# New issue orders, new PSUM banks and one period less in a hand-scheduled four-layer DiT kernel

## The chip, the cores and the metric

The kernel runs on one core of one Trainium2 chip. The metric is the device time of one execution in microseconds (us). The time of a kernel is the median of its runs.

## The reference, cut to what matters

An input of 16 batches of 128 tokens and 144 channels goes through four transformer blocks, one after the other. A vector of 144 numbers for each batch conditions every block: silu of it, times a matrix, gives six rows (shift, scale and gate, once for the attention and once for the MLP). The blocks differ in their norms and in whether q and k are normalised.

```python
mod = silu(c) @ w_ada + b_ada                    # six rows of 144 for each batch
h = norm(x) * (1 + scale_msa) + shift_msa
q, k, v = split(h @ w_qkv + b_qkv)               # 16 heads of 9
...                                              # layers 1 and 3 normalise q and k here
o = softmax(q @ k.T / 3) @ v
x = x + gate_msa * (o @ w_proj + b_proj)
h2 = norm(x) * (1 + scale_mlp) + shift_mlp
x = x + gate_mlp * (gelu(h2 @ w_fc1 + b_fc1) @ w_fc2 + b_fc2)
```

Layers 1 and 3 are the "normed" ones. Layer 3 also has a gain and a bias on the normalised q and k.

## The kernel before, in words

The work is cut into 64 batches (4 layers of 16), numbered b, and 32 pairs of batches, numbered p. The attention of a batch and the MLP of a pair are chains of small steps, each of them a helper of one engine that returns at once where its batch or pair does not exist. Every engine has one loop over a counter t (TensorE L773, ScalarE L955, VectorE L1355, GpSimd L1620, the DMA queue of SyncE L372). One turn of the loop is called a period: it calls every helper once for each of two batches or one pair, each at its own distance behind t. So the loops are a software pipeline written out by hand, and the order of the calls in a loop is the order in which the engine issues. An engine takes its instructions strictly in that order; semaphores tie the engines together.

The path of a batch through the helpers, with the engine:

- `modulate1` and, in layers 0 and 2, `modulate2` (VectorE, L1105): the normalised input times scale. In layers 1 and 3 GpSimd does the rest in `scale1` and `shift1` (L1438). `split1` to `split4` (GpSimd) cut the last 16 channels into three bf16 parts.
- `hT` (TensorE, L604) transposes, `copy_hA` and `copy_hB` (ScalarE) evict, `qkv_mm` multiplies.
- `copy_v` (ScalarE, L846) evicts v. In layers 1 and 3 `copy_qk`, `squares`, `square_sums`, the steps `guard` to `halley` (VectorE), `gain_root` (GpSimd, L1480, layer 1), `normalised` (VectorE, L1216), and `gain` and `bias` (GpSimd, L1488, layer 3) normalise q and k.
- `first_part` (ScalarE, L866), `remainder` (VectorE), `second_part` (ScalarE, L880), `first_slots` (VectorE) and `third_part` (GpSimd) lay the bf16 parts of q and k into a tile named stack. `stack_rows` (SyncE, L325) transposes that tile with a DMA into qkT.
- `query_scores` (TensorE, L634), `maxima` (VectorE, L1241, four of them of 0.6 us each), `max1` to `max4` (GpSimd), `mT_tr`, `copy_mT`, `maxima_rows` (SyncE, L338): the row maxima, which go into qkT as further rows.
- `key_scores` (TensorE, L657), `exps` (ScalarE, four), `values` (TensorE, L672), `copy_oT`, `ob`, `sums`, `divided`, `oT_tr`, `copy_otA`, `copy_otB`, `proj`, `gate` (VectorE, L1278), `add1` (GpSimd, L1549).

The path of a pair: `stats2`, `moments2`, `variance2`, `root2`, `modulate2_1`, `modulate2_2`, in the normed layers `scale2` and `shift2` (GpSimd, L1567), `split2_1` to `split2_4`, `h2T`, `copy_h2A`, `copy_h2B`, then `fc1` in five chunks (TensorE, L742), `gelu` in three (ScalarE, L942, with a table load before them at L936 and after them), `fc2` (TensorE, L757), `gate2` (VectorE, L1323), `add2`. `stats1`, `moments1`, `variance1` and `root1` make the statistics that `modulate1` of the same batches in the next layer needs.

PSUM has eight banks, and the constants L62 to L72 give each user its banks, for even and odd batches. A user may write a bank only when its former user's result has been read. The helpers `..._after` (L491 to L602) hold these waits: each gives a list of earlier readers, latest first, and TensorE waits for the first of the list that exists. Some of the waits that matter below: `f2_after` (L596) before chunk 4 of `fc1`, `w_after` (L600) before `fc2`, `hT_after`, `s23_after`, `k01_after` and `pj_after`.

The SyncE queue also loads modulation rows (432 KB each, broadcast to 128 partitions) for a later pair or layer (`next_mod1`, `next_mod2`, and `first_loads` for the first layer), weights, and it stores the result. `WS_AT` (L60) names the periods in which VectorE splits the small weight matrices of a layer in four steps (`split_weights`, L1022), at the end of its loop. `first_statistics` (L1060) and `first_root` (L1429) for the other batches of the input also stand at the end of their loops, in the first three periods.

In the loop of VectorE before, `modulate1(2 * t)` is the last of the ordered calls of period t, ahead of `split_weights` and `first_statistics`, and `modulate1(2 * t - 1)` is the third call.

Of the kernel before, what the change touches and what calls it, by code (L numbers as in the profile page):

```python
# [36 lines left out]
NP = L * PAIRS  # L37
# [22 lines left out]
WS_AT = (0, 3, 12, 20)  # L60
WA_AT = 24
HT_BANK = 2, 1  # L62
QKV_BANK = 0, 1
MT_BANK = 5, 6
AV_BANK = 7, 4
OB_BANK = 7, 6
OT_BANK = 3, 6
PJ_BANK = 2, 2
S_BANK = (6, 2, 3, 5), (4, 7, 3, 2)
K_BANK = (3, 2, 7, 5), (3, 4, 5, 6)  # L70
T2_BANK, W_BANK = 6, 4
F_BANK = 5, 6, 7  # L72


def build(nc, x_in, cT, wcat, wlast, masks, wproj, w2cat, aff, qkaff, ident, out):
    scratch = nc.dram_tensor("mod_scratch", (B, L, ACOLS), F32, kind="Internal").ap()
    ctx = ExitStack()
    with ctx:
# [202 lines left out]
        def _(sp):  # L281
# [90 lines left out]
            for t in range(NP + 11):  # L372
                stack_rows(2 * t - 5)
                next_mod1(t - 5)
                maxima_rows(2 * t - 6)
                next_mod2(t - 7)
                stack_rows(2 * t - 4)
                maxima_rows(2 * t - 5)
                first_loads(t)
                next_weights(t - 8)  # L380
                if t in (WS_AT[1] + 3, WS_AT[2] + 3):
                    next_ws(2 if t == WS_AT[1] + 3 else 3)
                result(t - 8)
# [4 lines left out]
        def _(pe):  # L388
# [102 lines left out]
            def hT_after(b):  # L491
                if b % 2 == 0:
                    after((pj_read, b - 7), (s1_read, b - 4), (k1_read, b - 6), (s3_read, b - 5),
                          (pj_read, b - 8), (hT_read, b - 2))
# [9 lines left out]
            def s01_after(b):  # L504
                if b % 2 == 0:
                    after((oT_read, b - 3), (mT_read, b - 1), (f1_read, b // 2 - 4), (ob_read, b - 3),
                          (T2_read, b // 2 - 4), (k3_read, b - 3), (s0_read, b - 2))
                    after((k1_read, b - 2), (s3_read, b - 1), (pj_read, b - 4), (hT_read, b + 2),
                          (pj_read, b - 5), (s1_read, b - 2))
                else:  # L510
                    after((av_read, b - 2), (k1_read, b - 2), (w_read, b // 2 - 4), (s0_read, b - 2))
                    after((ob_read, b - 3), (av_read, b - 3), (k2_read, b - 3), (f2_read, b // 2 - 4),
                          (s1_read, b - 2))

            def s23_after(b):
                if b % 2 == 0:
                    after((k0_read, b - 2), (s2_read, b - 1), (oT_read, b - 4), (k0_read, b - 3),
                          (s2_read, b - 2))
                    after((k3_read, b - 2), (f0_read, b // 2 - 4), (mT_read, b - 2), (k2_read, b - 3),
                          (s3_read, b - 2))  # L520
                else:
                    after((oT_read, b - 3), (k0_read, b - 2), (s2_read, b - 1), (k0_read, b - 3),
# [1232 lines left out]
```

## Time and profile before

| | us |
|---|---|
| Runs of the kernel | 604.11, 606.71, 608.62 |
| Median of the runs | 606.71 |
| The profiled execution | 605.08 |
| Its span, first to last instruction | 603.3 |
| Busy: TensorE, VectorE, ScalarE, GpSimd | 546.8, 471.7, 455.8, 394.2 |

The span and all rows of the trace are of the one profiled execution; 1.78 us of its own time lie around the span. Busy time of an engine is the time in which an instruction of it ran. A row of the timeline gives the start, the length, the engine, the line, the operation, the tiles and, in brackets, how long the engine had been idle and who ended the wait. Instructions of one line that follow each other are merged into one row.

### The profile page before, as it was taken

Reading aid. Unit: us, or ns where it says so; the run is one execution under the profiler, and the core shown is the slowest. Engines: PE = TensorE matmul, PEld = TensorE weight load, DVE = VectorE, ACT = ScalarE, POOL = GpSimd, SP = SyncE. Lnnn points to the kernel's source line nnn. Section 1 sums busy time; section 2 is a strip of 40 time slices with the busy share of each in tenths; the row PEclk is TensorE's granted clock in tenths of the full one; section 3 lists DMA queues with packets and bytes.
Section 4 is the critical chain, followed back from the end, with each engine's and each line's share of the span. In section 5 each row is a group of like instructions: output and inputs, shape, how many; then the busy total and the mean of one; then the engine's idle time right before and its main releaser. Section 6 shows DMA issues by size and latency. Waiting matters only on the chain.

```text
span 603.3 us, 19683 instructions
## 1 busy us (share of the span) xinstructions
PE 546.8 (91%) x6304; PEld 380.6 (63%) x6304; DVE 471.7 (78%) x1447; ACT 455.8 (76%) x1127; POOL 394.2 (65%) x1100
## 2 busy tenths in 40 slices
PE   6456689999999999999999999999999999999987
PEld 1123346677767766667676677777667666666765
DVE  2645556777999999999888888887989999989531
ACT  1024447878989998889788888878888988888764
POOL 3243334557677778777766655566888899997542
PEclk7855877999999999999999999999999999999999
DMA  8845487775554475384544455495344333333210
GB/s 228 278 61 128 109 180 181 171 176 145 150 114 114 131 133 131 99 209 122 126 117 110 111 131 133 133 194 137 108 122 108 97 90 81 74 72 82 49 32 30
DMA packets 162554, 75.35 MB, mean 125 GB/s; under 512 B 138634, under 2 KB 160266, under 8 KB 162454
## 3 DMA queue, kind: packets, MB, share of 16 engines
q1 hardware_dynamic: 160630, 71.92, 49.2%
q10 hardware_dynamic: 1824, 2.19, 1.2%
q8 instruction: 53, 0.87, 0.6%
q14 instruction: 47, 0.39, 0.2%
HBM read 38.34 MB, written 1.40 MB: 66 GB/s over the span
## 4 chain that ended last, share of the span: by engine, by line
PE 30%; DVE 27%; POOL 15%; issue 12%; DMA 9%; ACT 4%; SPq 1%; DVEq 1%; POOLq 0%; ACTq 0%
DVE mx L1247 11%; DMA qkT<-stack 6%; PE bank L768 5%; PE bank L685 5%; PE bank L631 3%; PE bank L754 3%; PE bank L645 2%; PE bank L668 2%; PE bank L721 2%; DVE stack L1239 1%; POOL x L1549 1%; POOL qy L1493 1%; PE bank L613 1%; POOL bs L1477 1%; POOL qy L1499 1%
## 5 line engine op out<-in xcount | busy, mean ns | idle before, releaser
L1247 DVE TENSOR_REDUCE mx<-bank 128x4 f32<-128x512 f32 x256 | 161.1, 680 | 16.1 <-PE bank L645 16.1
L900 ACT ACTIVATE e<-bank 128x512 f32<-128x512 f32 x256 | 146.7, 602 | 14.4 <-PE bank L668 13.6
L1508 POOL TENSOR_TENSOR stack<-rem,stack 128x144 bf16<-128x144 f32 x128 | 57.2, 458 | 73.7 <-ACT stack L886 73.7
L768 PE MATMUL bank<-w,gT 128*128 128x144 f32 (+1 forms) x640 | 103.0, 293 | 0.6 <-DVE mx L1247 0.6
L754 PE MATMUL bank<-h2A,wa 128*128 128x256 f32 x320 | 97.4, 394 | 6.5 <-DVE mx L1247 4.6
L768 PEld LDWEIGHTS bank<-w,gT 128*128 128x128 f32 (+1 forms) x640 | 86.5, 190 | 12.7 <-DVE mx L1247 8.8
L685 PE MATMUL bank<-e,v 128*32 128x128 f32 x2048 | 84.3, 283 | 4.0 <-ACT e L900 2.4
L685 PEld LDWEIGHTS bank<-e,v 128*32 128x32 f32 x2048 | 50.0, 110 | 34.4 <-issue 24.7
L631 PE MATMUL bank<-wa,hA 128*128 128x432 f32 x128 | 67.8, 614 | 3.3 <-DVE rem L1146 1.9
L754 PEld LDWEIGHTS bank<-h2A,wa 128*128 128x128 f32 x320 | 48.3, 189 | 21.9 <-DVE mx L1247 10.0
L886 ACT CAST stack<-rem 128x576 bf16<-128x576 f32 x64 | 49.0, 766 | 8.6 <-DVE rem L1146 7.0
L952 ACT ACTIVATE gT<-bank 128x512 f32<-128x512 f32 (+1 forms) x96 | 49.7, 520 | 5.5 <-PE bank L755 5.2
L645 PE MATMUL bank<-qkT 60*128 60x128 bf16 x1024 | 44.4, 226 | 9.4 <-DMA qkT<-stack 9.4
L668 PE MATMUL bank<-qkT 63*128 63x128 bf16 x1024 | 46.3, 221 | 5.1 <-issue 3.1
L645 PEld LDWEIGHTS bank<-qkT 60*128 60x128 bf16 x1024 | 31.4, 98 | 28.2 <-issue 13.7
L907 ACT COPY oT<-bank 128x256 f32<-128x256 f32 x64 | 23.8, 372 | 30.4 <-PE bank L685 30.4
L668 PEld LDWEIGHTS bank<-qkT 63*128 63x128 bf16 x1024 | 29.9, 95 | 24.4 <-issue 18.5
L755 PE MATMUL bank<-h2B,ws 99*128 99x256 bf16 x160 | 43.8, 274 | 0.0
L1459 POOL TENSOR_TENSOR bs<-hs,zeros 128x48 bf16<-128x48 f32 x64 | 18.8, 293 | 37.2 <-DVE hs L1131 35.7
L1278 DVE TENSOR_TENSOR gated<-bank,mod 128x144 f32<-128x144 f32 x64 | 19.4, 303 | 28.7 <-PE bank L722 28.7
L936 ACT ACT_TABLE_LOAD x32 | 41.1, 1283 | 0.6
L940 ACT ACT_TABLE_LOAD x31 | 39.8, 1283 | 0.6
(143 smaller groups left out, 1289.2 us busy)
## 6 DMA issues: line engine op xcount, KB each, us to landing
mod<-mod_scratch SPq DMA_DIRECT2D x60, 432.0 KB, 4.0
wa<-in_wcat SPq DMA_DIRECT2D x4, 576.0 KB, 5.9
qkT<-mT SPq DMA_DIRECT2D x128, 6.0 KB
mod<-in_wcat SPq DMA_DIRECT2D x4, 432.0 KB, 6.8
mod<-mod_scratch ACTq DMA_DIRECT2D x4, 432.0 KB, 6.0
ws_raw<-in_wlast SPq DMA_DIRECT2D x4, 414.6 KB
w<-in_w2cat SPq DMA_DIRECT2D x4, 360.0 KB, 6.3
out_x<-x SPq DMA_DIRECT2D x8, 144.0 KB, 1.9
```

The source lines that it names most:

```text
L631: pe.matmul(dst, hA[:, par, :], wa[:, w, QKV:QKV + 3 * C], start=True, stop=False)
L645: mm = pe.matmul(bank[S_BANK[par][2 * h + half]][:, a * T:(a + 1) * T], qT[r, u, i, :], kT[r, u, i, :], start=True, stop=True)
L668: mm = pe.matmul(bank[K_BANK[par][2 * h + half]][:, a * T:(a + 1) * T], kT[r, u, i, :], qT[r, u, i, :], start=True, stop=True)
L685: mm = pe.matmul(bank[AV_BANK[par]][VW * a:VW * (a + 1), h * T:(h + 1) * T], v_flat[:, at_head:at_head + VW], e[:, par, g * GRP + a, :], s ...
L754: pe.matmul(dst, wa[:, w, cols], h2A[:, par, :], start=True, stop=False)
L755: pe.matmul(dst, ws[:, w, cols], h2B[:, par, :], start=False, stop=True).then_inc(fc1_pe[c], 1)
L768: mm = pe.matmul(bank[W_BANK][:, u * C:(u + 1) * C], gT[0:k, par, c, u * T:(u + 1) * T], w2[0:k, w, c, :], start=(c == 0), stop=(c == FC - 1))
L886: act.copy(dst, src).then_inc(x2_rdy, 1)
L900: act.activation(e[:, par, g * GRP:(g + 1) * GRP, :], bank[K_BANK[par][g]][:], ACT.Exp, scale=float(D) ** -0.5).then_inc(e_rdy[g], 1)
L952: act.activation(gT[0:m, p % 2, cs, :], bank[F_BANK[k]][0:m, 0:width], ACT.Gelu_apprx_tanh if p < 2 * PAIRS else ACT.Gelu).then_inc(gelu_r ...
L1247: dve.tensor_reduce(mx[:, par, g * GRP:(g + 1) * GRP], bank[S_BANK[par][g]][:].rearrange("p (h k) -> p h k", k=T), AX_X, ALU.max).then_inc ...
L1508: pool.tensor_tensor(slots[:, of, k, 0:D], heads(rem[:, par, :])[:, of, :], slots[:, of, 3, 0:D], ALU.subtract).then_inc((x3q_rdy, x3k_rdy ...
```

## The change

All loops make one period less (`NP + 8` to `NP + 7`, on SyncE `NP + 11` to `NP + 10`), and every helper's distance behind t is smaller by one; at the seam some calls move from the end of one turn to the start of the next or back. `WS_AT` and `WA_AT` move by one with it. `first_loads`, `first_statistics` and `first_root` keep their t. Within the loops some calls change places, most PSUM banks change, and the lists of readers follow the banks. No instruction is added or taken out, and none changes its shape.

```diff
-WS_AT = (0, 3, 12, 20)
-WA_AT = 24
-HT_BANK = 2, 1
+WS_AT = (0, 2, 11, 19)
+WA_AT = 23
+HT_BANK = 6, 1
-MT_BANK = 5, 6
+MT_BANK = 5, 4
-OT_BANK = 3, 6
-PJ_BANK = 2, 2
-S_BANK = (6, 2, 3, 5), (4, 7, 3, 2)
-K_BANK = (3, 2, 7, 5), (3, 4, 5, 6)
-T2_BANK, W_BANK = 6, 4
-F_BANK = 5, 6, 7
+OT_BANK = 2, 6
+PJ_BANK = 3, 3
+S_BANK = (4, 2, 5, 3), (4, 7, 3, 2)
+K_BANK = (2, 7, 6, 3), (6, 4, 2, 5)
+T2_BANK, W_BANK = 7, 5
+F_BANK = 5, 6, 5
...
             def f2_after(p):
-                after((s1_read, 2 * p + 7), (ob_read, 2 * p + 4), (av_read, 2 * p + 4), (k2_read, 2 * p + 4),
-                      (f2_read, p - 1))
+                after((f0_read, p), (mT_read, 2 * p + 6), (k3_read, 2 * p + 5), (s2_read, 2 * p + 6),
+                      (w_read, p - 1), (f2_read, p - 1))
             def w_after(p):
-                after((s0_read, 2 * p + 7), (av_read, 2 * p + 5), (k1_read, 2 * p + 5), (w_read, p - 1))
+                after((f2_read, p), (f0_read, p), (mT_read, 2 * p + 6), (k3_read, 2 * p + 5),
+                      (s2_read, 2 * p + 6), (w_read, p - 1))
             def s23_after(b):
                 if b % 2 == 0:
...
+                    after((w_read, b // 2 - 4), (f2_read, b // 2 - 4), (f0_read, b // 2 - 4), (mT_read, b - 2),
+                          (k3_read, b - 3), (s2_read, b - 2))
```

SyncE:

```diff
-            for t in range(NP + 11):
-                stack_rows(2 * t - 5)
-                next_mod1(t - 5)
-                maxima_rows(2 * t - 6)
-                next_mod2(t - 7)
-                stack_rows(2 * t - 4)
-                maxima_rows(2 * t - 5)
+            for t in range(NP + 10):
+                next_mod2(t - 6)
+                stack_rows(2 * t - 3)
+                next_mod1(t - 4)
+                maxima_rows(2 * t - 4)
+                stack_rows(2 * t - 2)
+                maxima_rows(2 * t - 3)
                 first_loads(t)
-                next_weights(t - 8)
+                next_weights(t - 6)
```

The other engines, where the order itself changes; calls that keep their place among their neighbours are left out. TensorE:

```diff
+                key_scores(2 * t - 5, 0)
+                key_scores(2 * t - 5, 1)
+                ob(2 * t - 6)
+                proj(2 * t - 7)
+                hT(2 * t)
+                values(2 * t - 5, 0)
...
+                key_scores(2 * t - 4, 1)
+                key_scores(2 * t - 4, 0)
```

ScalarE:

```diff
+                first_part(2 * t - 2)
+                copy_v(2 * t - 1)
+                gelu(t - 5, 0)
+                second_part(2 * t - 2)
+                first_part(2 * t - 1)
+                gelu(t - 5, 1)
+                gelu(t - 5, 2)
```

VectorE:

```diff
+                modulate1(2 * t)
+                stats1(t - 7, 1)
+                moments2(2 * t - 8)
+                modulate2(2 * t)
+                gate2(t - 6)
+                modulate2_2(t - 5, 0)
+                modulate1(2 * t + 1)
+                maxima(2 * t - 4, 0)
...
+                halley(t - 1, 3)
+                stats1(t - 7, 0)
+                normalised(2 * t - 2)
...
+                first_slots(2 * t - 1)
+                variance1(t - 7)
...
+                square_sums(2 * t)
+                add2(t - 6)
```

GpSimd:

```diff
+                shift2(t - 5)
+                scale1(2 * t)
+                shift1(2 * t)
...
+                max4(2 * t - 4)
+                shift1(2 * t + 1)
+                split1(2 * t + 1)
+                gain_root(t - 1)
+                add1(2 * t - 7)
+                split2(2 * t + 1)
+                gain(2 * t - 2)
+                bias(2 * t - 2)
+                gain(2 * t - 1)
+                split3(2 * t + 1)
+                bias(2 * t - 1)
```

Before, the same places read: TensorE `key_scores(odd, 0)`, `proj`, `ob`, `key_scores(odd, 1)`, `values`, `hT`, and `key_scores(even, 0)` ahead of `(even, 1)`; ScalarE `first_part`, `gelu 0`, `second_part`, `first_part`, `gelu 1`, `copy_v`, `gelu 2`; VectorE `square_sums`, `modulate1(even)`, end of the turn, `modulate2_2`, `first_slots(odd)`, `modulate1(odd)`, `gate2`, `modulate2(even)`, `maxima`; GpSimd `scale1`, `shift1`, `shift2` at the head, and `max4`, `add1`, `shift1`, `gain_root`, `split1`, `split2`, `gain`, `bias`, `gain`, `bias`, `split3` behind.

## Rows read from the trace of the kernel before

**Rows 1.** Windows: stretch, length, busy (count) of PE, PEld, DVE, ACT, POOL; clock, DMA, GB/s.

```profile
102.38:215.65 113.27, 111.22 (x1366) 80.98 (x1366) 98.66 (x312) 99.41 (x248) 74.79 (x229) 1.00 0.60 145
215.65:284.85 69.20, 65.25 (x783) 46.16 (x782) 66.00 (x212) 59.76 (x148) 54.62 (x145) 1.00 0.57 140
284.85:430.56 145.71, 142.54 (x1758) 103.58 (x1757) 121.83 (x362) 121.80 (x301) 93.46 (x289) 1.00 0.53 130
430.56:533.21 102.65, 97.54 (x1171) 69.09 (x1171) 94.57 (x295) 88.58 (x223) 93.28 (x234) 1.00 0.39 96
533.21:565.80 32.59, 29.93 (x380) 21.71 (x379) 25.52 (x70) 27.17 (x63) 23.88 (x57) 1.00 0.33 77
```

**Rows 2.** ScalarE timeline: the GELU table load of pair 0.

```profile
102.38 1.28 ACT L936 ACT_TABLE_LOAD   x1
```

**Rows 3.** VectorE, GpSimd and TensorE timeline, 24 to 29 us.

```profile
24.07 0.37 DVE L1119 SCALAR_TENSOR_TENSOR hs<-x,mv,mod 128x144 f32<-128x144 f32 x1 [0.29 <-DMA mod<-mod_scratch]
...
26.11 0.64 DVE L1131 SCALAR_TENSOR_TENSOR hs<-hs,rstd,mod 128x144 f32<-128x144 f32 x2
...
26.05 1.01 POOL L1432 TENSOR_TENSOR rstd<-var,half_neg 128x4 f32<-128x4 f32 x1 [8.25 <-DVE var L1072]
...
27.03 0.28 POOL L1459 TENSOR_TENSOR bs<-hs,zeros 128x48 bf16<-128x48 f32 x1
...
28.49 0.45 PE L613 MATMUL bank<-idf,hs 128*128 128x128 f32 x1 [6.90 <-POOL bs L1477]
```

**Rows 4.** SyncE's queue and TensorE, 41 to 51 us.

```profile
41.58 1.07 SPq L247 DMA_DIRECT2D mod<-mod_scratch  x2
...
42.82 5.09 SPq L335 DMA_TRANSPOSE qkT<-stack  x1
...
49.95 1.03 PE L645 MATMUL bank<-qkT 60*128 60x128 bf16 x16 [1.37 <-DMA qkT<-stack]
```

**Rows 5.** GpSimd's add1 and VectorE's normalised in one period of layer 1.

```profile
249.15 0.57 POOL L1549 TENSOR_TENSOR x<-x,gated 128x144 f32<-128x144 f32 x1
...
250.51 0.92 DVE L1227 TENSOR_TENSOR qy<-qkv,qrs 128x288 f32<-128x288 f32 x2 [0.45 <-POOL qrs L1486]
```

**Rows 6.** VectorE's split_weights and GpSimd's scale1, layer 1.

```profile
224.59 1.32 DVE L1025 SCALAR_TENSOR_TENSOR ws_tmp<-ws_part,part_mask,ws_raw 99x1072 f32<-99x1072 bf16 x1
...
224.75 1.75 POOL L1443 TENSOR_TENSOR hs<-hs,mod 128x144 f32<-128x144 f32 x1 [0.17 <-DVE hs L1121]
```

**Rows 7.** GpSimd and VectorE where scale2, modulate1 and scale1 meet, layer 3.

```profile
524.48 0.80 POOL L1565 TENSOR_TENSOR hs<-hs,mod 128x288 f32<-128x288 f32 x1
...
524.53 0.83 DVE L1123 TENSOR_SCALAR hs<-x,mv,rstd 128x144 f32<-128x144 f32 x1
...
525.44 0.50 POOL L1443 TENSOR_TENSOR hs<-hs,mod 128x144 f32<-128x144 f32 x1 [0.17 <-DVE hs L1123]
...
439.13 0.34 DVE L1123 TENSOR_SCALAR hs<-x,mv,rstd 128x144 f32<-128x144 f32 x1
```

**Rows 8.** Waits in total, times, longest, TensorE, 100 to 580 us.

```profile
PE bank L754 <- DVE mx L1247: 4.6, 8, 0.8
```

**Rows 9.** TensorE, ScalarE and GpSimd around the third GELU of a pair, layer 3.

```profile
503.01 0.70 PE L754 MATMUL bank<-h2A,wa 128*128 128x256 f32 x2 [0.45 <-DVE mx L1247]
...
504.57 0.90 PE L768 MATMUL bank<-w,gT 128*128 128x144 f32 x6
...
503.87 0.29 ACT L851 COPY v<-bank 128x144 f32<-128x144 f32 x1
...
504.03 0.38 ACT L952 ACTIVATE gT<-bank 64x256 f32<-64x256 f32 x1
...
502.96 0.34 POOL L1471 TENSOR_TENSOR bs<-bs_rem,zeros 128x32 bf16<-128x32 f32 x1
```

**Rows 10.** VectorE's gate2 and TensorE's next query_scores, layer 3.

```profile
508.95 0.45 DVE L1328 TENSOR_TENSOR gated<-bank,mod 128x288 f32<-128x288 f32 x1
...
509.38 0.69 PE L645 MATMUL bank<-qkT 60*128 60x128 bf16 x16
```

More of the change, by code:

```diff
@@ L565, in ob_after @@
                 else:
[L566 removed]
+                    after((hT_read, b + 5), (k0_read, b), (oT_read, b - 2), (k2_read, b - 1),
                           (f1_read, b // 2 - 3), (ob_read, b - 2))
@@ new lines, in _ @@
+            for t in range(NP + 7):
+                values(2 * t - 6, 0)
+                query_scores(2 * t - 4, 0)
+                query_scores(2 * t - 4, 1)
+                qkv_mm(2 * t - 1)
+                values(2 * t - 6, 1)
+                key_scores(2 * t - 5, 0)
[4 more added lines that the diff above has]
+                values(2 * t - 5, 0)
+                oT_tr(2 * t - 6)
+                h2T(t - 5)
+                mT_tr(2 * t - 4)
+                values(2 * t - 5, 1)
+                proj(2 * t - 6)
+                fc1(t - 5, 0)
+                ob(2 * t - 5)
+                fc1(t - 5, 1)
+                query_scores(2 * t - 3, 0)
+                query_scores(2 * t - 3, 1)
+                fc1(t - 5, 2)
+                fc1(t - 5, 3)
+                fc1(t - 5, 4)
+                qkv_mm(2 * t)
+                fc2(t - 5, 0, (0, 1, 2))
+                key_scores(2 * t - 4, 1)
+                key_scores(2 * t - 4, 0)
+                fc2(t - 5, 0, (3, 4))
+                mT_tr(2 * t - 3)
+                hT(2 * t + 1)
+                fc2(t - 5, 1, (0, 1, 2))
+                oT_tr(2 * t - 5)
+                fc2(t - 5, 1, (3, 4))
@@ new lines, in _ @@
+            for t in range(NP + 7):
+                shift2(t - 5)
+                scale1(2 * t)
+                shift1(2 * t)
+                split1(2 * t)
+                split2_1(t - 5)
+                split2(2 * t)
+                third_part(2 * t - 3, 1)
+                split3(2 * t)
+                third_part(2 * t - 3, 0)
+                split4(2 * t)
+                max1(2 * t - 4)
+                split2_2(t - 5)
+                max2(2 * t - 4)
+                split2_3(t - 5)
+                scale1(2 * t + 1)
+                split2_4(t - 5)
+                max3(2 * t - 4)
+                max4(2 * t - 4)
[9 more added lines that the diff above has]
+                bias(2 * t - 1)
+                split4(2 * t + 1)
+                third_part(2 * t - 2, 1)
+                third_part(2 * t - 2, 0)
+                add1(2 * t - 6)
+                root2(t - 4)
+                max1(2 * t - 3)
+                max2(2 * t - 3)
+                max3(2 * t - 3)
+                max4(2 * t - 3)
+                root1(t - 7)
+                scale2(t - 4)
```

322 lines of the change are left out of this document (111 added, 211 removed).

## The prediction, made before the change was run

> **What bounds the kernel now.** I read the busy time first, then the timelines of the engines, then the chain of waits. The GELU table loads mark the periods, one for each pair, the first at 102.38 us [rows 2]; the bounds of the five stretches are the table loads of pairs 0, 7, 11, 20, 26 and 28 [rows 1]. So a period takes 113.27 / 7 = 16.18 us in the first stretch, 69.20 / 4 = 17.30 in the second, 145.71 / 9 = 16.19 in the third, 102.65 / 6 = 17.11 in the fourth, 16.30 in the fifth. What the reader is to see there:
>
> - In the 18 short periods of stretches one, three and five TensorE is busy 98, 98 and 92% (111.22 of 113.27, 142.54 of 145.71, 29.93 of 32.59), at the full granted clock. The work cannot shrink: per short period TensorE needs 283.69 / 18 = 15.76 us, the period is 291.57 / 18 = 16.20.
> - In the ten long periods, where both the attention and the MLP of a normed layer are in flight, no engine is full: TensorE 94 and 95%, VectorE 95 and 92%, GpSimd 79 and 91%. The chain of waits runs there from VectorE through GpSimd and ScalarE back to VectorE. An order of issue can change a period of that kind.
> - The first 102 us are the fill. TensorE idles there in long pieces, behind single transfers and small chains [rows 3, 4].
>
> So there are three places where an order can pay, and the floor of TensorE under all of them.
>
> **The change part by part.** First, what "one period less" is worth. Period 0 before holds `modulate1(0)` and nothing of TensorE's; the last period of 40 holds nothing of TensorE's either. I moved the old index by one and laid the loops side by side: `hT`, `qkv_mm`, scores, values, `fc1` and `fc2` of a pair keep their distance from each other. The end of the old turn is the start of the new. So I cost the missing turn itself at zero: TensorE's work of 37 turns stays. The edits that remain are local.
>
> *The start.* Before, VectorE does `modulate1(0)` at 24.07, then `first_statistics(1)`, then `modulate1(1)`, and only at 26.11 `modulate2(0)`. GpSimd does `first_root(1)` at 26.05 for 1.01 us ahead of `split1(0)` at 27.03, and `hT(0)` starts at 28.49, after TensorE sat idle for 6.90 [rows 3]. Now `modulate2(0)` stands in the same turn, ahead of the statistics, and `split1(0)` ahead of `first_root(1)`. `modulate2(0)` starts at 24.07 + 0.37 = 24.44 and takes 0.32 (0.64 for the two merged ones), so `split1(0)` starts at about 24.8 in place of 27.03, and `hT(0)` follows as before 1.46 later: 26.2. Gain 2.3 us. The statistics and the root then lie beside `hT(0)` and `qkv_mm(0)`.
>
> *The SyncE queue.* `first_loads` keeps its t, the pipeline is a turn earlier, so the loads come one turn later for the work. Before, two loads of modulation rows, issued at 41.58, stand directly ahead of the transpose of batch 1 (42.82, which holds the queue for 5.09), and TensorE waits 1.37 for it [rows 4]. Now both stand behind that transpose. Gain 1.4. The loads are not saved: those with the weight parts come to stand ahead of transposes of two batches later, where the work is denser. Their cost before batch 5 moves to batch 7; I take that shift as even, with a bound of 1.4 either way from the same row. Later, in every period with a modulation load, `next_mod2` now stands ahead of `stack_rows(odd)` and waits for `gate2`; queued behind it are the transpose, for which `query_scores(odd)` waits, and both maxima transfers. `gate2` ends in the first us of the turn, long before `third_part` makes the stack ready, so the wait is free; the load in front of the transpose could cost up to 1.4 (the wait of rows 4, under two loads) or gain as much for the even batch, which loses its load in front. I take zero.
>
> *Layer 1 (four long periods).* `normalised` waits 0.45 for `gain_root` on GpSimd [rows 5]. Ahead of `gain_root`, `add1` (0.57) goes behind it and `split1` (0.28 [rows 3]) before it: 0.29 earlier, 4 x 0.29 = 1.2 us gain, between 0 (VectorE is 95% busy and is next) and 4 x 0.45 = 1.8.
>
> *The weight splits.* Twelve steps, four of them in the long periods of layer 1, move from behind `modulate1(even)` to ahead of the next one. Before, a step of 1.32 runs beside `scale1`, which then takes 1.75 [rows 6] where it takes 0.50 elsewhere [rows 7]: 1.25 on GpSimd's path. Now the step is 1.32 on VectorE's path into `modulate1`. I take zero; where one of the two is covered, the bound is 4 x 1.3 = 5.2 either way.
>
> *GpSimd's head.* `shift2` now stands ahead of `scale1`, so it can run while GpSimd would wait 0.17 for `modulate1` [rows 7]; with the 0.08 from `modulate1`'s end (525.36) to the start of `scale1` (525.44) that is 0.25 for each of six long periods of layer 3: 1.5 us gain, from 0 to 1.5.
>
> The trace also shows `modulate1` taking 0.83 beside `scale2` (0.80, both from 524.5) and 0.34 where GpSimd stands still [rows 7]. The Trainium skill, "SBUF — State Buffer", section "Who interferes with whom", says that a VectorE `tensor_scalar` in its two-port form and a GpSimd instruction exclude each other for a whole instruction, the first come holding the port. By that rule, with which these rows agree, `shift2` and `modulate1` cannot share the gap; GpSimd's 1.5 would be zero and the sum 598.5.
>
> *The banks.* `fc1` chunk 4 moves from a bank that `maxima` reads to the bank of chunks 0 and 1, so it no longer waits for VectorE (4.6 us in all, 8 times [rows 8]), but for the first `gelu` of its pair. ScalarE begins that one some 0.3 later than before, as `copy_v` (0.29) stands ahead of it [rows 9], still ahead of chunk 4. Half of the 4.6 comes in long periods that have other bounds; I take 1.8, from 0 to 4.6.
>
> `fc2` moves into the same bank 5: its first chunk now waits for the *third* `gelu`, which reads chunk 4. Before, the third ended at 504.03 + 0.38 = 504.41 and `fc2` began at 504.57 [rows 9]: the margin is 0.16. `copy_v` moved forward gives its slot of 0.16 (503.87 to 504.03) back to the third `gelu`. I take zero, and keep the loss for a rival.
>
> `gate2` must now empty bank 5 before the second half of `query_scores(even)`, where it had until `key_scores(odd)`. Before it ended at 509.40, and the second half of the group from 509.38 starts at about 509.7 [rows 10]. Before `gate2` now stand two steps of statistics in place of `first_slots` and the second `modulate1`, so it ends earlier. Zero. The other waits of the new banks (`hT(even)` for the first of the four exponentials, `proj(odd)` for the fourth maximum, `query_scores(odd)` for `gate`) are for readers that the trace shows done by then. `first_slots(odd)` and `hT(even)` come earlier, `variance2` one maximum later; each has slack in the periods I followed.
>
> Sum: 2.3 + 1.4 + 1.2 + 1.5 + 1.8 = 8.2 us. From the profiled execution's 605.08 that is 596.9; I say 597.0. This execution lies 1.6 below the median of the runs shown, 606.71, so the change against that median would read as -1.6%.
>
> **The rivals.** (a) Only the start pays. Every period keeps its length, because the chain of a period only changes hands: 605.08 - 3.7 = 601.4. For it: the new order of a steady period is nearly the old one. Against it: the 0.45 waits in rows 5 and 9 have a named cause that goes.
>
> (b) Slower: the third GELU gates `fc2`. The place is bank 5, the price the lateness of ScalarE, in each of 32 periods. If ScalarE comes later by the `copy_v` slot of 0.16 and, in layer 3, by `split3` (0.34 [rows 9]), which now stands ahead of `bias` of the odd batch, TensorE waits up to 0.16 + 0.30 = 0.46 a pair: 32 x 0.46 = 14.7 more, less the 3.7 of the start: 616.1. It decides from the point where the third `gelu` ends later than `qkv_mm(even)`. For it: the margin is only 0.16. Against it: ScalarE waits for others just ahead of that place, which absorbs the shift.
>
> (c) The loops of the long periods open wholly: 4 x (17.30 - 16.20) + 6 x (17.11 - 16.20) = 9.9, the short ones lose half of their 0.44 to the floor, 18 x 0.22 = 4.0, with the start 3.7: 587.5. A whole saved period of 16.2, taking the "one less" at its word, would give about the same, 588.9; against that speaks that TensorE had nothing in the turn that goes.
>
> **How the numbers follow.** The forecast has 0.45, (a) 0.28, (b) 0.14, (c) 0.13. The bounds of the forecast's terms: the gains kept at the start give -3.7 with 1.4 either way, the others 0 to 7.9, the splits 5.2 either way. The range goes from just below (c), 586, to 610, which leaves out half of (b) and a little on the other side. About 1% is what a measurement of this kernel can tell from no change, 600.6 to 612.8 around the median. Faster by more: most of the forecast (0.38), all of (c) and a bit of (a), 0.55. Within 1%: most of (a), the upper edge of the forecast, the mild part of (b), 0.33. Slower by more: 0.12.
>
> **What would show it.** `hT(0)` at about 26 us and the table load of pair 0 at about 98.7 in place of 102.38: the start is right. Long periods of 17.0 in layer 1 and 16.9 in layer 3, short ones of 16.1: the other terms. No wait of `fc1` for the maxima. Wrong: TensorE idle ahead of `fc2` with ScalarE as the releaser, or ahead of `query_scores(even)` with `gate2` as the releaser; a table load of pair 0 no earlier than 101; a transposed stack that lands later behind its new neighbour in the queue.

## The result, and the profile after

The changed kernel takes 619.62 us (median of 4 runs, 617.79 to 621.33), the kernel before 606.9 beside it: a ratio of 1.021, 95% interval 1.016 to 1.027. It is slower, where faster was forecast. The profiled execution spans 616.5 us, 13.2 more than that of before.

Where the 13.2 us came from can be read by the GELU table loads, as in [rows 1, 2]. The time from one to another:

| stretch | before | after | difference |
|---|---|---|---|
| start to pair 0 | 102.38 | 97.09 | -5.29 |
| pairs 0 to 3 | 48.75 | 56.28 | +7.53 |
| pairs 3 to 7 | 64.52 | 65.97 | +1.45 |
| pairs 7 to 11 (long, layer 1) | 69.20 | 73.04 | +3.84 |
| pairs 11 to 20 | 145.71 | 146.28 | +0.57 |
| pairs 20 to 26 (long, layer 3) | 102.65 | 104.39 | +1.74 |
| pairs 26 to 28 | 32.59 | 34.06 | +1.47 |
| pair 28 to the end of the span | 37.50 | 39.39 | +1.89 |

The windows of the changed kernel, with the columns of [rows 1]; first the three periods of pairs 0 to 3, then its stretches from pair 7 on:

```profile
97.09:112.59 15.50, 15.47 (x198) 11.60 (x197) 12.37 (x33) 13.22 (x33) 8.23 (x29) 1.00 0.50 145
112.59:135.74 23.15, 18.22 (x197) 13.04 (x196) 12.06 (x36) 13.40 (x33) 8.31 (x30) 0.85 0.71 164
135.74:153.37 17.63, 15.59 (x196) 11.38 (x195) 12.24 (x39) 13.64 (x34) 10.38 (x33) 1.00 0.66 168
...
219.34:292.38 73.04, 64.32 (x782) 46.57 (x782) 68.35 (x212) 59.33 (x149) 54.71 (x145) 1.00 0.57 134
292.38:438.66 146.28, 142.45 (x1757) 104.51 (x1757) 121.56 (x360) 120.72 (x302) 92.64 (x289) 1.00 0.55 130
438.66:543.05 104.39, 99.25 (x1172) 69.03 (x1172) 94.59 (x293) 88.22 (x222) 91.33 (x235) 1.00 0.41 92
543.05:577.11 34.06, 30.22 (x380) 21.75 (x380) 25.60 (x71) 27.20 (x64) 24.08 (x57) 1.00 0.31 74
```

TensorE's work is the same (the counts agree to one or two), except in one period: from 112.59 its 197 matmuls take 18.22 us where other periods of that stretch need 15.5, and the granted clock is 0.85. That period alone is 23.15 us long. The queue of SyncE, and TensorE behind it, show why:

```profile
105.78 0.43 SPq L316 DMA_DIRECT2D qk_g<-in_qkaff  x1
106.26 0.46 SPq L317 DMA_DIRECT2D qk_b<-in_qkaff  x1
106.76 0.95 SPq L247 DMA_DIRECT2D mod<-mod_scratch  x2
107.75 0.47 SPq L253 DMA_DIRECT2D wb<-in_wproj  x1
108.26 0.41 SPq L275 DMA_DIRECT2D ws_raw<-in_wlast  x1
108.72 0.65 SPq L247 DMA_DIRECT2D mod<-mod_scratch  x1
109.55 7.26 SPq L335 DMA_TRANSPOSE qkT<-stack  x1
...
118.89 1.03 PE L645 MATMUL bank<-qkT 60*128 60x128 bf16 x16 [4.90 <-DMA qkT<-stack]
119.85 1.22 PE L754 MATMUL bank<-h2A,wa 128*128 128x256 f32 x2
```

Seven loads stand directly in front of the transpose of batch 9, which holds the queue for 7.26 us ([rows 4]: 5.09 behind two loads). TensorE waits 4.90 for it, and then runs at the lower of its two clock levels, 1.2 GHz (granted clock 0.50 from 118.89 to 124): `query_scores` takes 1.03, where a steady period has 0.55 to 0.7. The wait and the slow matmuls behind it make that period 6.3 us longer than the 16.84 that it took before. In the next one TensorE waits 2.0 for a transpose behind three loads, which holds the queue for 3.97, at the full clock: 17.63, before 15.92.

In the kernel before, five loads of this kind (the gain and bias rows, two of modulation rows, a weight part) stood in front of the transpose of batch 7:

```profile
97.34 4.58 SPq L335 DMA_TRANSPOSE qkT<-stack  x1
...
104.06 0.63 PE L645 MATMUL bank<-qkT 60*128 60x128 bf16 x16 [0.27 <-DMA qkT<-stack]
```

It held the queue for 4.58, but TensorE waited only 0.27 for it.

The start came out better than forecast. Rows of the changed kernel that answer to [rows 2, 3], the write of the modulation rows first:

```profile
22.96 1.69 SPq L271 DMA_DIRECT2D mod_scratch<-m_sb  x4
23.24 0.37 DVE L1119 SCALAR_TENSOR_TENSOR hs<-x,mv,mod 128x144 f32<-128x144 f32 x1 [0.30 <-DMA mod<-mod_scratch]
23.65 0.37 DVE L1131 SCALAR_TENSOR_TENSOR hs<-hs,rstd,mod 128x144 f32<-128x144 f32 x1
24.16 0.28 POOL L1459 TENSOR_TENSOR bs<-hs,zeros 128x48 bf16<-128x48 f32 x1 [6.94 <-DVE hs L1131]
25.65 0.45 PE L613 MATMUL bank<-idf,hs 128*128 128x128 f32 x1 [5.52 <-POOL bs L1477]
...
97.09 1.28 ACT L936 ACT_TABLE_LOAD   x1
```

That write comes at 23.81 in the profile of before, and between 21.2 and 24.2 in those of the kernels below, with the same program ahead of it. So 0.85 of the 5.29 is not the change's; from the write to pair 0's table load it is 78.57 before and 74.13 after, a gain of 4.44. One execution tells that gain to 1 or 2 us: with the old start it is 78.2 to 80.4 in three kernels, with the new one 71.9 to 75.7 in the others.

The long periods of layer 1, VectorE, GpSimd and TensorE, where [rows 6] showed the weight step beside `scale1`, and of layer 3, as [rows 7]:

```profile
264.88 1.87 DVE L1025 SCALAR_TENSOR_TENSOR ws<-ws_part,part_mask,ws_tmp 99x1072 bf16<-99x1072 bf16 x1
265.70 1.78 POOL L1572 TENSOR_TENSOR hs<-hs,mod 128x288 f32<-128x288 f32 x1
266.68 0.90 DVE L1121 TENSOR_SCALAR hs<-x,rstd 128x144 f32<-128x144 f32 x1
267.80 0.42 DVE L1328 TENSOR_TENSOR gated<-bank,mod 128x288 f32<-128x288 f32 x1
268.32 0.40 PE L645 MATMUL bank<-qkT 60*128 60x128 bf16 x8 [1.61 <-issue]
...
517.50 0.89 POOL L1572 TENSOR_TENSOR hs<-hs,mod 128x288 f32<-128x288 f32 x1
517.65 0.83 DVE L1123 TENSOR_SCALAR hs<-x,mv,rstd 128x144 f32<-128x144 f32 x1
518.56 0.49 POOL L1443 TENSOR_TENSOR hs<-hs,mod 128x144 f32<-128x144 f32 x1 [0.17 <-DVE hs L1123]
```

In layer 1 the weight step delays `modulate1` and `gate2`, and TensorE stands 1.61 us in the middle of `query_scores(even)`, until `gate2` has read bank 5. In layer 3 `shift2` fills the gap of GpSimd, but `modulate1` takes 0.83 beside it, as in [rows 7], and `scale1` waits for it again with the same 0.17.

TensorE's waits in total, 90 to 590 us, times, longest, to be held against [rows 8], and two rows of the last periods, as [rows 9]:

```profile
PE bank L645 <- DMA qkT<-stack: 11.1, 8, 4.9
PE bank L668 <- DVE mx L1247: 5.0, 10, 0.8
PE bank L768 <- ACT gT L952: 4.1, 9, 1.0
PE bank L645 <- issue: 3.9, 5, 1.6
...
PE bank L754 <- ACT gT L952: 1.5, 7, 0.2
```

```profile
581.50 1.00 PE L768 MATMUL bank<-w,gT 128*128 128x144 f32 x6 [0.47 <-ACT gT L952]
...
594.91 2.23 PE L768 MATMUL bank<-w,gT 128*128 128x144 f32 x16 [0.47 <-ACT gT L952]
```

The wait of `fc1` for the maxima (4.6 before) is gone. In its place stand `fc2` and chunk 4 behind the GELUs (4.1 and 1.5) and `key_scores` behind the maxima (5.0).

### The profile page after: what moved, and what is told of

It reads as the page before. It is cut to its first block, busy times and chain, and to the rows that moved or that the text cites. A ratio compares the mean times of both kernels' runs of the same rounds, so it can differ in the third digit from the quotient of the medians.

```text
span 616.5 us, 19684 instructions
## 1 busy us (share of the span) xinstructions
PE 548.2 (89%) x6304; PEld 383.3 (62%) x6304; DVE 474.2 (77%) x1447; ACT 454.1 (74%) x1127; POOL 391.2 (63%) x1100
## 4 chain that ended last, share of the span: by engine, by line
PE 37%; DVE 24%; DMA 11%; issue 11%; POOL 9%; ACT 6%; SPq 0%; DVEq 0%; ACTq 0%; POOLq 0%
PE bank L768 9%; DVE mx L1247 9%; DMA qkT<-stack 9%; PE bank L754 5%; PE bank L685 4%; PE bank L631 4%; PE bank L645 3%; PE bank L668 3%; POOL qy L1499 2%; POOL qy L1493 2%; ACT e L900 2%; ACT gT L952 1%; PE bank L721 1%; PE bank L755 1%; DVE qss L1152 1%
## 5 line engine op out<-in xcount | busy, mean ns | idle before, releaser
L900 ACT ACTIVATE e<-bank 128x512 f32<-128x512 f32 x256 | 142.8, 601 | 14.8 <-PE bank L668 14.2
L685 PEld LDWEIGHTS bank<-e,v 128*32 128x32 f32 x2048 | 49.3, 110 | 31.6 <-issue 21.2
L952 ACT ACTIVATE gT<-bank 128x512 f32<-128x512 f32 (+1 forms) x96 | 48.2, 523 | 12.4 <-PE bank L755 12.2
L668 PE MATMUL bank<-qkT 63*128 63x128 bf16 x1024 | 41.3, 220 | 9.2 <-DVE mx L1247 8.5
L1523 POOL TENSOR_TENSOR m<-mx,zeros 128x16 bf16<-128x16 f32 x64 | 14.1, 221 | 47.2 <-DVE mx L1247 45.7
```

What stands on the lines that cost most here:

```text
L668: mm = pe.matmul(bank[K_BANK[par][2 * h + half]][:, a * T:(a + 1) * T], kT[r, u, i, :], qT[r, u, i, :], start=True, stop=True)
L685: mm = pe.matmul(bank[AV_BANK[par]][VW * a:VW * (a + 1), h * T:(h + 1) * T], v_flat[:, at_head:at_head + VW], e[:, par, g * GRP + a, :], s ...
L900: act.activation(e[:, par, g * GRP:(g + 1) * GRP, :], bank[K_BANK[par][g]][:], ACT.Exp, scale=float(D) ** -0.5).then_inc(e_rdy[g], 1)
L952: act.activation(gT[0:m, p % 2, cs, :], bank[F_BANK[k]][0:m, 0:width], ACT.Gelu_apprx_tanh if p < 2 * PAIRS else ACT.Gelu).then_inc(gelu_r ...
```

## The experiments

Times are medians; a ratio is to the kernel before on the same chip, with its 95% interval. Where a difference lies inside the noise of whole runs, the table loads decide. They are read from one execution of each kernel, so where the granted clock fell in a period it is given. Pair numbers are those of the table above.

**The loads alone undone.**

```diff
+            first_loads(0)
             for t in range(NP + 10):
...
-                first_loads(t)
+                first_loads(t + 1)
```

> All of first_loads, and the load of the raw small weights of layer 2 with it, stand one turn earlier in the SyncE queue of the changed kernel, so at the same distance from the work as before. Theory (pile-up in the queue): the changed kernel's GELU table loads of pairs 0 and 3 lie 56.28 us apart (97.09 and 153.37), before 48.75 (102.38 and 151.13). If seven loads in front of one transpose make that, the distance goes back to 48.8 to 50, TensorE's wait of 4.90 at 118.9 goes, the start loses up to 1.4 again (two loads ahead of batch 1's transpose), and the time is 619.6 - 7 + 1 = about 613.5. Rival (the new orders and banks cost TensorE there whatever the loads do): the distance stays at 55 to 57 and the time within 2 of 619.6.

617.65 us, ratio 1.016 (1.012 to 1.020). Pairs 0 to 3 take 50.02, and the longest wait there for a transpose is 2.5: the pile-up is the cause of 6.3 of the 7.5 us of that stretch. The start lost nothing: 74.28 from the write, where up to 1.4 was expected. The total fell by 2 in the medians and by 5.1 in the profiled spans, less than expected: layer 1, which this edit doesn't touch, took 74.31, with two of its periods at a granted clock of 0.92 and 0.91 (20.09 and 19.84, in the changed kernel 18.68 and 18.82 at 1.00).

**next_mod2 back.**

```diff
-                next_mod2(t - 6)
                 stack_rows(2 * t - 3)
                 next_mod1(t - 4)
                 maxima_rows(2 * t - 4)
+                next_mod2(t - 6)
```

> next_mod2 goes back behind the maxima rows of the even batch in the SyncE queue of the changed kernel; all else stays. Theory (the load in front of the odd batch's transpose costs): transposes are held 2.7 to 3.5 us on SyncE in layer 1 with it (before 1.7), and TensorE waits for the stack. Without it the stretch from pair 7's to pair 11's table load, 73.04 us in the changed kernel and 69.20 before, loses 1.5 to 2.5, the time 2 to 4, to about 616.5. Rival (the transfer is hidden, as the prediction took it): the stretch keeps 72.5 to 73.5 and the time stays within 1.5 of 619.6.

614.63 us, ratio 1.013 (1.008 to 1.018). The time fell by 5.0, a little more than the theory's 2 to 4; the place is another. Transposes in layer 1 hold the queue 1.6 again (one of them 3.10), yet pairs 7 to 11 take 73.89, again with two periods at 0.91. The other two take 17.69 and 16.74, against 17.63 and 16.75 with the loads alone undone, where `next_mod2` still stands in front: it was hidden there. The gain lies in pairs 0 to 3 (53.18, one load fewer in front of each of two transposes) and in pair 17 to 18 (15.99 for 16.94), where three weight loads stand in the queue.

**The weight steps behind gate2.** The calls of `split_weights` and `centre_weights` go from the end of turn t to the place behind `gate2` in turn t + 1.

> The steps of split_weights and centre_weights go behind gate2 of the next turn on VectorE in the changed kernel, so behind modulate1(even) as before, and behind gate2 as well. Theory (the step of 1.3 to 1.9 us delays modulate1 and gate2, and bank 5 makes query_scores(even) wait for gate2): TensorE's wait of 1.61 at 268.3 and its likes go; the stretch from pair 7's to pair 11's table load, 73.04 us, loses 4 x 0.8 to 1.3, so 3 to 5, and the time goes to about 615.5. Rival (a step costs the same wherever it stands, since VectorE is 92 to 95% busy there): 72.5 to 73.5 and within 1.5 of 619.6.

619.62 us, ratio 1.020 (1.017 to 1.023). Pairs 7 to 11: 71.45, 1.6 less. But pair 17 to 18 took 20.76 in place of 16.94: there the transpose behind three weight loads and a modulation load landed late, TensorE waited 2.35, and the granted clock of that period was 0.92. In the changed kernel the same four loads stand there, with a wait of 1.14 and a clock of 1.00; whether the edit makes that difference is not shown.

**fc1 chunk 4 in another bank.**

```diff
-F_BANK = 5, 6, 5
+F_BANK = 5, 6, 7
```

The lists of readers follow.

> In the changed kernel chunk 4 of fc1 goes to bank 7 in place of bank 5, with the lists of readers that follow. So it waits again for the second maximum of the odd batch, and fc2 no longer for the third GELU. Theory (rival b of the prediction was partly true, bank 5 costs 0.3 to 1.0 where ScalarE is late, above all in the drain): TensorE's waits at fc2 for gT (4.1 in all from 90 to 590, and 1.00, 0.47, 0.47, 0.47, 0.47 in the drain) go, the maxima's 4.6 before chunk 4 come back in part: the last 39 us from pair 28's table load shorten by 1.5 to 2, the time is 615 to 618. Rival (the one wait takes the place of the other): the time stays within 1.5 of 619.6 and the drain within 0.5.

632.24 us, ratio 1.043 (1.039 to 1.047): both were wrong. TensorE's waits, 90 to 600 us:

```profile
PE bank L753 <- DVE mx L1246: 30.1, 27, 2.4
PE bank L644 <- DMA qkT<-stack: 9.9, 5, 4.8
```

In the new order of VectorE the maximum that bank 7 waits for is the second of four, before it was the first; the wait is 30.1, not 4.6. Against bank 7, the shared bank 5 is worth far more than it costs; a third bank was not tried. Only the drain behaved as expected: from pair 28's table load to the end it takes 37.73 in place of 39.39, 1.66 less, so most of the 1.89 lost there is the third GELU's in bank 5.

**Four parts undone together**: the loads, `next_mod2`, the weight steps, and on GpSimd `split3` of the odd batch behind its `bias`.

> Four parts of the change undone together in the changed kernel: first_loads one turn earlier, next_mod2 behind the maxima rows, the weight steps behind gate2 of the next turn, split3(odd) behind bias(odd) on GpSimd. Theory (the loss is these four plus the drain): pairs 0 to 3 in 48.8 to 49.5 us (changed kernel 56.28, first_loads alone undone 50.02, before 48.75); pairs 7 to 11 in 69.5 to 71.5 (73.04; weight steps alone 71.45; before 69.20); pairs 17 to 20 in 48 to 48.5 (48.82); pairs 20 to 26 in 102.2 to 102.8 (104.39 in the changed kernel and 104.29 to 104.33 in the runs without split3), since the 0.43 of split3 stands on the chain of the layer; the drain stays at 1 to 2 over before. Time 604 to 607. Rival (split3 lies beside other work): pairs 20 to 26 stay at 104.3. Rival (the undone parts don't add up, since each only uncovers the next wait): 609 to 613.

614.17 us, ratio 1.014 (1.010 to 1.018). Pairs 0 to 3: 48.30, all of that loss, at a granted clock of 1.00. Pairs 7 to 11: 71.45. But pairs 20 to 26 take 106.88: `split3` ahead of `bias` was a gain of 0.4 a period, not a cost. That part of the theory fell, and the total with it; the second rival, 609 to 613, came nearest.

**The first two GELUs forward** on ScalarE, ahead of `first_part(even)` and `first_part(odd)`, in addition.

> As the kernel with the four parts undone, and on ScalarE the first GELU goes ahead of first_part(even) and the second ahead of first_part(odd). Theory (fc2 in bank 5 waits for the third GELU because ScalarE first waits for GpSimd's bias in first_part): TensorE's waits for gT at fc1 chunk 4 and at fc2 go in layer 3; pairs 20 to 26 lose a further 1 to 2.5 us, to 100.5 to 101.5, and the time is 1.5 to 3 under that of the kernel with the four parts undone. Rival (the GELU in front only delays the parts of q and k, which stand on the same chain): pairs 20 to 26 the same or longer, and layers 0 and 2 longer by 0.2 to 0.5 a period.

626.98 us, ratio 1.034 (1.031 to 1.038). Worse by 0.4 a period in pairs 3 to 7 and by 0.8 in pairs 11 to 20; layer 3 as without it (106.72). The waits for gT at `fc2` in layer 3 grew to 3.4. The GELU in front delays the parts of q and k, as the rival said.

**The weight steps ahead of gate2**, behind `modulate1(even)`, otherwise as the four parts.

> As the kernel with the four parts undone, but the weight steps stand behind modulate1(even) and ahead of gate2, exactly where they stood before. Theory (the price of a step is the delay of gate2, which the new bank 5 puts in front of query_scores(even)): the periods of pairs 8 and 10, which hold the two long steps, are again 18.6 to 20, and pairs 7 to 11 take 1 to 3 us more than with the steps behind gate2. Rival (the price is the delay of modulate1): pairs 7 to 11 the same within 0.5.

613.04 us, ratio 1.012 (1.007 to 1.017). Pairs 7 to 11: 70.70, no worse than the 71.45 behind `gate2`, though TensorE still stands up to 1.0 in the middle of `query_scores(even)` and `shift2` takes 1.91 beside a step. So the delay of `gate2` is not the price of a step; the delay of `modulate1` is what remains, as the rival said. The queue is that of the four parts, yet pairs 0 to 3 take 50.45, not 48.30: a wait of 2.13 for a transpose behind three loads, and a clock of 0.91 behind it.

**The kernel before with the new start alone.**

```diff
-                modulate2(2 * t - 2)
+                if t > 1:
+                    modulate2(2 * t - 2)
...
                 modulate1(2 * t)
+                if t == 0:
+                    modulate2(0)
...
-                if t < 3:
-                    first_root(t + 1)
...
                 split4(2 * t - 2)
+                if 1 <= t < 4:
+                    first_root(t)
```

> The kernel before with the start alone: modulate2(0) directly behind modulate1(0) in the turn 0, and each first_root behind split4 of the next turn. Theory (the start of the change is a gain of its own, and what follows keeps the length of before): from the last write of the modulation rows at 23.81 us to pair 0's table load the kernel before takes 78.57, the changed one 74.13; here it takes 76 to 77, 1.5 to 2.3 less, the pairs behind keep the distances of before (48.75 from pair 0 to 3, 69.20 from 7 to 11), and the time is 604.5 to 606, 2 under before. Rival (the gain at the start is lost again at the next transpose behind its two loads): the table load of pair 0 stays within 0.5 and the time within 1.

603.33 us, ratio 0.997 (0.994 to 0.999). From the write at 23.15 to pair 0's table load: 74.28, a gain of 4.3. That is the whole gain of the change at the start, with the old queue. Pairs 0 to 3 then took 51.01, so half was lost again behind loads; the stretches from pair 3 on are those of before to 0.1, but for pairs 26 to 28 (33.26).

**gate2 late**: the changed kernel with the loads and `next_mod2` undone, the weight steps behind `modulate1(even)`, `split3` as in the change, and `gate2` directly ahead of the maxima.

> The changed kernel with first_loads one turn earlier, next_mod2 behind the maxima rows, the weight steps behind modulate1(even), split3 left where the change put it, and gate2 moved behind modulate2_2 and modulate1(odd), directly ahead of the maxima, as before. Theory (gate2 waits for the end of fc2 at the head of the turn, and behind that wait stand modulate2_2 and modulate1(odd), 0.35 each, which before ran ahead of it): pairs 20 to 26 lose 0.2 to 0.4 a period, from 104.3 to 102.3 to 103.2; pairs 7 to 11 go from 70.70 (weight steps behind modulate1 alone) to 69.2 to 70; layer 0, pairs 3 to 7, from 65.5 to 64.6 to 65.2; the time is 608 to 610. Rival (bank 5 makes gate2 urgent for query_scores(even), so its later place costs as much as it gives): pairs 20 to 26 at 104 to 106 and a wait of TensorE in the middle of query_scores(even).

615.64 us, ratio 1.014 (1.011 to 1.018). The rival holds: pairs 20 to 26 take 104.52, 7 to 11 71.98, 3 to 7 66.02. TensorE paused in the middle of `query_scores(even)`, up to 0.6 in layer 3 and 1.5 in layer 1.

**The kernel before with the new start and the first loads spread.**

```diff
                 next_mod1(t - 5)
+                if 3 <= t < 3 + PAIRS // 2:
+                    load_mod(sp, 0, 0, PAIRS // 2 + t - 3)
                 maxima_rows(2 * t - 6)
                 next_mod2(t - 7)
+                if 3 <= t < 3 + PAIRS:
+                    load_mod(sp, 0, 1, t - 3)
```

The two `load_mod` calls of `first_loads` go. The gain and bias rows go from turn 5 to turn 3, `next_ws(2)` from turn 6 to turn 7.

> The kernel before with the new start, and its first loads spread over the queue: the two loads of modulation rows of a turn at the places of next_mod1 and next_mod2 of the next turn, the gain and bias rows of layer 3 at turn 3, the raw small weights of layer 2 at turn 7. Theory (a transpose is late by what stands directly ahead of it in the queue; one load at a time is free): pair 0's table load at 95.5 to 97.5 and pairs 0 to 3 in 48 to 49 us (with the start alone 97.43 and 51.01), so a time of 600 to 601.5. Rival (the bytes count and not the places): pairs 0 to 3 stay at 51 and the time at 603.

602.54 us, ratio 0.993 (0.990 to 0.996), the fastest of all, ahead of both kernels. Its queue, 107 to 127 us, without the maxima rows:

```profile
107.25 0.42 SPq L253 DMA_DIRECT2D w<-in_w2cat  x1
109.76 1.70 SPq L330 DMA_TRANSPOSE qkT<-stack  x1
111.50 0.58 SPq L247 DMA_DIRECT2D mod<-mod_scratch  x1
...
115.66 0.93 SPq L247 DMA_DIRECT2D mod<-mod_scratch  x2
118.49 2.21 SPq L330 DMA_TRANSPOSE qkT<-stack  x1
```

With one or two loads between transposes these hold the queue 1.70 and 2.21, and pairs 0 to 3 take 48.11: the places count, as the same bytes are moved. But pair 0's table load comes at 98.63, later than the theory's 95.5 to 97.5, and the time misses its 600 to 601.5.

**The kernel before with gate2 early.**

```diff
+                gate2(t - 7)
                 modulate2_2(t - 6, 0)
                 first_slots(2 * t - 5)
                 modulate1(2 * t - 1)
-                gate2(t - 7)
```

> The kernel before with one edit: gate2 moved ahead of modulate2_2, first_slots(odd) and modulate1(odd), to the head of the turn, where the change has it. Theory (what stands behind gate2's wait for fc2 comes late): pairs 20 to 26, 102.65 before, take 103.5 to 105; pairs 3 to 7, 64.52, take 65 to 66; pairs 7 to 11, 69.20, take 70 to 71; the time is 608 to 611. Rival (the new place is free, and the loss of these layers comes from another edit): the three stretches within 0.4 of before and the time within 1.5 of 606.

609.72 us, ratio 1.005 (1.002 to 1.007). Pairs 20 to 26: 105.24, 2.6 more; 3 to 7: 65.31; but 7 to 11 stay at 69.17. Pair 27 to 28 took 18.03 at a granted clock of 0.91, which the queue edit below shows too (18.04); it is not counted here. A wait of VectorE in five periods of layer 3 (total, times, longest) that is not among those of before:

```profile
DVE gated L1328 <- PE bank L768: 3.3, 5, 0.8
```

**The kernel before with the new queue alone.**

```diff
+                next_mod2(t - 7)
                 stack_rows(2 * t - 5)
                 next_mod1(t - 5)
                 maxima_rows(2 * t - 6)
-                next_mod2(t - 7)
...
-                first_loads(t)
+                first_loads(t - 1)
```

> The kernel before with the SyncE queue of the change alone: first_loads one turn later for the work, so that the raw small weights of layer 2 come together with the gain and bias rows, two loads of modulation rows and a weight part, and next_mod2 at the head of the turn ahead of the odd batch's transpose. Theory (the queue alone makes the loss): pairs 0 to 3 take 55 to 57.5 us (before 48.75, changed kernel 56.28, change with these parts undone 48.30), TensorE waits some 5 for the transpose behind the seven loads; from pair 7 on the distances are those of before within 0.5, but for pairs 17 to 18, 0.5 to 1 longer; the start gains up to 1.4; the time is 611 to 614. Rival (the denser new orders are needed for the loss): pairs 0 to 3 in 49 to 52, and the time within 3 of 606.

617.38 us, ratio 1.018 (1.014 to 1.021): these lines, alone in the old kernel, lose nearly what the whole change loses. Windows of pairs 0 to 3:

```profile
101.14:116.89 15.75, 15.75 (x197) 11.59 (x197) 12.57 (x33) 13.48 (x33) 8.01 (x28) 1.00 0.55 164
116.89:139.31 22.42, 17.91 (x197) 12.97 (x197) 12.14 (x34) 13.63 (x33) 8.11 (x30) 0.85 0.76 162
139.31:159.59 20.28, 17.52 (x197) 12.46 (x197) 12.11 (x38) 13.78 (x33) 11.09 (x35) 0.92 0.60 137
```

Together 58.45, beyond the expected 57.5, with a wait of 4.51. Pair 17 to 18 kept 16.27; the loss behind the weight loads fell in pair 18 to 19 (20.28, clock 0.92, after a wait of 2.85), and was larger than expected. The changed kernel lost 0.6 in those two periods together, this one 4.3, so that the two totals lie so near each other is in part chance.

**The second GELU ahead of first_part(odd)**, on top of gate2 late.

> As the kernel with gate2 late, and on ScalarE the second GELU ahead of first_part(odd), which waits for GpSimd's bias. Theory (rival b of the prediction: the third GELU gates fc2 through bank 5, and ScalarE reaches it late because first_part(odd) waits for GpSimd): TensorE's waits for gT at fc2, 1.9 us in five periods, go, and pairs 20 to 26, 104.52 with gate2 late alone, take 102.2 to 103.4. Rival (first_part(odd) then comes late, and the loop through the parts of the odd batch, its maxima and key_scores closes at the same length): pairs 20 to 26 at 104 to 107, with the wait for gT gone or shorter all the same.

617.08 us, ratio 1.016 (1.010 to 1.022); half of each. The waits for gT at `fc2` in layer 3 (1.9 in five periods) are gone and pairs 20 to 26 take 103.67, 0.85 less, but not the 102.2 to 103.4 of the theory. The largest share of the chain that ends last is then VectorE's maxima, as the rival said. The pair 27 to 28 took 19.78 at a granted clock of 0.83, so the total doesn't show that gain.

## Why the prediction was wrong, point by point

**The SyncE queue is the step that failed, and the dearest of several.** The prediction took the loads that move from batch 5 to batch 7 "as even, with a bound of 1.4 either way from the same row". That row shows two loads ahead of a transpose. The step counted the loads that move, but not those that they would meet: `next_ws(2)` moves one turn forward with `WS_AT`, `first_loads` stays, and `next_mod2` comes to the head of the turn, so seven loads gather in front of one transpose. It followed the loads of one turn, from batch 5 to batch 7; there TensorE's wait went from 1.71 (86.85) to none. Those of the next turn, from batch 7 to batch 9, are in no term: there it went from 0.27 to 4.90. Measured: +7.53 in pairs 0 to 3, +1.27 with the loads alone undone, between -0.45 and +1.78 with `next_mod2` and further parts undone too, +9.70 when put alone into the old kernel. A bound of 1.4, read behind two loads, could not hold for seven. Part of the price was in no term at all: the matmuls at the lower clock behind a wait of 4 to 5 us, 18.22 for some 15.5. The queue is not the whole loss: with it and other parts undone, three kernels were still 8 to 9 us behind the old one on the same chip.

`next_mod2` ahead of the odd transpose was taken at zero, rightly for the layers' steady periods and wrongly wherever weights or first loads stand in the same queue.

**The start**: forecast -2.3 for `hT(0)` and -1.4 behind it, so -3.7; measured -4.4 after taking off the earlier arrival of the data. The new order of VectorE and GpSimd is right in mechanism: `hT(0)` comes 2.41 after `modulate1(0)`, before 4.42. The 1.4 for the transpose is not: the wait of 1.37 goes, but with the two loads back in front of it the start is as short (74.28 from the write); the new order alone gives 4.3, the new queue alone 0.35 (78.22). That the sum came near is in part luck.

**The weight splits**, taken as zero within 5.2: they cost. Put back behind `modulate1` and `gate2`, with nothing else undone, layer 1 takes 71.45 in place of 73.04, so some 1.6 of its 3.84 is theirs; 70.70, with three other parts undone, would make it 2.3. As the delay of `gate2` is ruled out, the price is `modulate1` behind a step; that is argued by exclusion. The steps in these periods take 1.87, 0.71 and 1.87 us, not four times 1.3. The rows above add why GpSimd got nothing back: `shift2`, now beside the step, takes 1.78 where `scale2`, of the same shape, takes 0.80 in [rows 7]. The Trainium skill, "SBUF — State Buffer", section "Who interferes with whom", says that a VectorE instruction with two SBUF inputs contends with a GpSimd instruction that reads SBUF; this case's rows agree, the step taking 1.87 there and 1.32 in [rows 6]. The gain of 1.2 from `gain_root` did not come either: `normalised` waits 2.0 us in four long periods, before 1.7.

**GpSimd's head**: 1.5 was forecast, none came, as the rows of layer 3 show. The prediction had weighed the same section of the Trainium skill, by which the term is zero, but kept it in its sum; these rows agree with the section.

**gate2**, taken as zero because it "ends earlier": the step asked who waits for `gate2`, not what is queued behind its wait. At the head of the turn `modulate2_2` and `modulate1(odd)` stand behind it until `fc2` has ended. Alone in the old kernel that costs 2.6 in layer 3 and 0.8 in pairs 3 to 7. In the changed kernel, moving it back doesn't help: bank 5 must be empty for `query_scores(even)`. So that `gate2` makes the 1.74 of layer 3 there is likely, not shown.

**The banks**: the wait for the maxima went, as forecast. The third GELU does gate `fc2`, by 0.37 a period in layer 3 and 0.47 to 1.00 in the drain, as rival (b) had it, with a price near the 0.46 of its sum; but it bites in 9 places from 90 to 590 us and in the drain, not in 32: 4.1 us, and of the drain's 1.89 most. It did not make the main loss. So the total came out near rival (b)'s 616.1 for another reason.

Three of the four signs that the prediction named for being wrong came: TensorE idle ahead of `fc2` and of `query_scores(even)`, and the stack that lands later.

What stays open: 1.5 to 2.2 us of layer 1, which the weight steps don't explain; which of the loops of layer 3 (the odd batch's parts, the GELUs and bank 5, the maxima) is the last one, since undoing each uncovered the next; and how the 1.47 us of pairs 26 to 28 divide between `fc2`'s wait and the order of `key_scores`.

## What to carry to other kernels

When a loop gets shallower, write out for every turn what each DMA queue will hold, and count what stands in front of each latency-critical transfer after the shift: calls keyed to an absolute turn and calls keyed to a stage move against each other. For a wait that moves forward in an engine's order, price what is queued behind it, not only who waits for its result. A gain at one place (the start) is best taken alone: with the loads spread it was worth 0.7%, where the whole change lost 2.1%.

## What the runs showed of the hardware

A late transfer can cost more than the wait. After TensorE stood 4.90 us, its granted clock was 0.50 from 118.89 to 124 us and 0.85 over the period, whose matmuls took 18.22 in place of some 15.5. After waits of 2.35 (the weight steps behind `gate2`) and 2.85 (the new queue alone) it was 0.92, with 17.42 and 17.43, where the period ahead of the latter has 15.79.

The length of the wait alone did not decide it. With the loads alone undone a wait of 2.48 for a transpose left the clock at 1.00; with the weight steps ahead of `gate2` one of 2.13 was followed by 0.91 and 17.06. The same pause of 1.6 in the middle of `query_scores(even)` left 1.00 in the changed kernel (pair 7 to 8: 18.68) and was followed by 0.92 with the loads alone undone (20.09). The period of pair 27 to 28 took 15.90 at a granted clock of 1.00 in the kernel before, and 18.04 and 19.78 at 0.91 and 0.83 in two kernels of this study.

A DMA transpose's hold on the queue was longer with loads directly ahead of it: 1.7 behind one load well before it, 2.21 behind two, 5.09 behind two close ahead, 7.26 and 7.38 behind seven. Their number alone does not set it: in the kernel before it was 6.30 behind three loads (issued at 78.50) and 4.58 behind five. What TensorE paid for a hold depended on the place: 0.27 for that one of 4.58 in the kernel before, 2.35 for one of 4.36 in pair 17 to 18 with the weight steps behind `gate2`.
